# Gate and up by seven block products in place of eight, in a fused mixing and feed-forward kernel

**Trace summary.** How to read it: one execution, slowest core, us unless ns; L and a number is a source line. 1 busy time by engine, 2 the same in 40 slices (tenths; PEclk the granted TensorE clock), 3 DMA queues, 4 the chain that set the end, 5 groups by cost and what they waited for, 6 DMA issues and landing times.

```text
span 1048.5 us, 15562 instructions
## 1 busy us (share of the span) xinstructions
PE 1019.8 (97%) x4744; PEld 470.7 (45%) x4744; DVE 621.1 (59%) x1136; ACT 280.7 (27%) x440; POOL 144.3 (14%) x133
## 2 busy tenths in 40 slices
PE   4689999999999999999999999999999999999998
PEld 4434444444444444444444444444444444444443
DVE  5969655656655656555556565565665555655434
ACT  5564222222122222222222222222212222222111
POOL 5344110011010011010111101001101001111000
PEclk9899999999999999999999999999999999999999
DMA  8320202011020200102020010201002020000012
GB/s 234 42 33 3 30 0 33 0 22 12 0 32 0 32 0 16 16 0 32 0 32 0 8 24 0 32 0 26 6 0 32 0 32 0 0 1 0 1 60 101
DMA packets 142803, 23.35 MB, mean 22 GB/s; under 512 B 138048, under 2 KB 138048, under 8 KB 142784
## 3 DMA queue, kind: packets, MB, share of 16 engines
q1 hardware_dynamic: 141840, 21.80, 12.0%
q10 hardware_dynamic: 432, 0.79, 0.2%
q0 software_dynamic: 512, 0.53, 0.2%
HBM read 18.89 MB, written 4.19 MB: 22 GB/s over the span
## 4 chain that ended last, share of the span: by engine, by line
PE 94%; DVE 2%; DMA 1%; POOL 1%; ACT 1%; issue 0%; DVEq 0%
PE bank L733 31%; PE bank L735 31%; PE bank L734 31%; POOL mix L317 1%; PE bank L718 1%; DMA who<-itok_B 1%; DMA mix<-L_cond_weights,row 1%; DVE w_row L514 0%; DVE codes L502 0%; DVE w_col L525 0%; DVE inter_lo L637 0%; DVE shifted L494 0%; DVE scale_now L506 0%; DVE mix_pair L562 0%; ACT h_full L409 0%
## 5 line engine op out<-in xcount | busy, mean ns | idle before, releaser
L733 PE MATMUL bank<-h_hi,w_hi 128*128 (+1 forms) x1024 | 389.1, 380 | 3.4 <-DVE h_lo L555 2.2
L734 PE MATMUL bank<-h_lo,w_hi 128*128 (+1 forms) x1024 | 389.1, 380 | 0.0
L735 PE MATMUL bank<-h_hi,w_lo 128*128 (+1 forms) x1024 | 388.9, 380 | 0.0
L632 DVE SCALAR_TENSOR_TENSOR inter<-gelu,inter_unit,bank 128x512 f32<-128x512 f32 x128 | 95.5, 746 | 341.6 <-PE bank L735 341.6
L325 POOL TENSOR_TENSOR w_lo<-w_col,w_hi 128x512 f32 (+1 forms) x96 | 111.5, 1162 | 800.1 <-ACT w_hi L395 800.0
L733 PE MATMUL bank<-w_hi,inter_hi 128*128 128x512 f16 (+1 forms) x512 | 194.8, 380 | 2.6 <-DVE inter_lo L637 2.6
L734 PE MATMUL bank<-w_lo,inter_hi 128*128 128x512 f16 (+1 forms) x512 | 194.6, 380 | 0.0
L735 PE MATMUL bank<-w_down_small,inter_lo 128*128 128x512 f16 (+1 forms) x512 | 194.6, 380 | 0.0
L443 ACT ACTIVATE gelu<-bank,gate_unit 128x512 f32<-128x512 f32 x128 | 87.8, 686 | 358.9 <-PE bank L735 358.9
L644 DVE SCALAR_TENSOR_TENSOR acc<-bank,down_unit,acc 128x512 f32 (+1 forms) x256 | 178.8, 740 | 2.0 <-PE bank L735 2.0
L457 ACT ACTIVATE inter_hi<-inter 128x512 f16<-128x512 f32 x128 | 80.5, 629 | 289.5 <-DVE inter L632 286.3
(11 more groups left out here) (51 smaller groups left out, 227.1 us busy)
## 6 DMA issues: line engine op xcount, KB each, us to landing
acc<-x SPq DMA_DIRECT2D x8, 512.0 KB, 5.9
packed<-L_ffn_gate_W_packed SPq DMA_DIRECT2D x64, 64.0 KB, 1.9
packed<-L_ffn_up_W_packed SPq DMA_DIRECT2D x64, 64.0 KB, 1.9
packed<-L_ffn_down_W_packed SPq DMA_DIRECT2D x64, 64.0 KB, 2.2
out<-acc SPq DMA_DIRECT2D x16, 256.0 KB, 2.1
scales<-L_ffn_gate_scales SPq DMA_DIRECT2D x64, 4.0 KB, 1.9
scales<-L_ffn_up_scales SPq DMA_DIRECT2D x64, 4.0 KB, 1.9
scales<-L_ffn_down_scales SPq DMA_DIRECT2D x64, 4.0 KB, 2.1
```

The costliest lines, as they stand in the source:

```text
L632: nc.vector.scalar_tensor_tensor(inter[:, c, :], gelu[:, c, :], inter_unit[:, :], up_ps[c], ALU.mult, ALU.mult).then_inc(inter_done, 1)
L733: nc.tensor.matmul(ps, a_hi, b_hi, start=(n == 0), stop=False)
L734: nc.tensor.matmul(ps, a_hi, b_lo, start=False, stop=False)
L735: last = nc.tensor.matmul(ps, a_lo, b_hi_for_lo, start=False, stop=(n == len(terms) - 1))
```

**Old kernel.**

| what | value |
|---|---|
| time, median of 3 (lowest to highest) | 1049.57 us (1048.93 to 1050.24) |
| profiled execution: its time, its span | 1050.26 us, 1048.5 us |
| PE busy | 1019.8 us, 97% of the span |
| DVE busy | 621.1 us, 59% |
| ACT busy | 280.7 us, 27% |
| POOL busy | 144.3 us, 14% |
| matmuls of 512 columns: gate and up, down | 3,072 and 1,536 |
| granted PE clock, share of full, over the span | 0.993 |
| PE in the chain that ended last | 94% of the span |

**Task.**

```python
h  = einsum('bct,bcd->bdt', x, cond_w[itok])       # 32 x 64 x 512, float32
xt = h.reshape(2048, 512)
Wg, Wu, Wd = (dequant_nvfp4(q, s) for q, s in ...)  # 4096 x 512, 4096 x 512, 512 x 4096
gate, up = xt @ Wg.T, xt @ Wu.T                     # 2048 x 4096 each
out = x + ((gelu_tanh(gate) * up) @ Wd.T).reshape(32, 64, 512)
```

**Change tried.** The weights of a kind (gate, up) are taken as 2 by 2 blocks: two row blocks of 128 by two halves of the contraction (256 each). The hidden layer is taken as 2 by 2 blocks: two halves of the contraction by two groups of 512 tokens. The four quarters of the result (two row blocks by two token groups) come from seven block products of sums and differences of the blocks. A unit is now 256 MLP rows by 1,024 tokens; there are 32 units, each pair of rows for the first half of the tokens and then for the second.

- PE: per unit 7 products for gate and 7 for up, 6 matmuls each, and 8 tiles of down for the unit before, 6 matmuls each, in the order of `PE_ORDER`. Gate and up hold three banks each, down has two (before it had four).
- DVE: per unit ten sums of a product in PSUM and a part in SBUF; the first product is copied to SBUF by ACT.
- POOL: four sums of weight blocks for each kind and chunk, low parts of seven operands, and the scaling of the codes, which DVE did (DVE still scales the first chunk's gate and up).
- Hidden layer: seven operands with high and low parts for each half of the tokens. The first half is made ahead of the first unit, the second half during the first two; its tiles are worked straight from `acc`.
- The loops over chunks are written out.

```diff
+A11, A12, A22, S1, S2, S3, S4 = range(7)
+B11, B21, B22, T4, T1, T2, T3 = range(7)
+FACTORS = {1: (A11, B11), 2: (A12, B21), 3: (S4, B22), 4: (A22, T4), 5: (S1, T1), 6: (S2, T2), 7: (S3, T3)}
+X, V, Z = range(3)
+BANK_OF = {1: X, 2: X, 6: V, 7: V, 4: V, 5: Z, 3: Z}
+OPENS = (1, 6, 5)
...
+PE_ORDER = ((GATE, 1), (GATE, 6), (UP, 1), 0, (UP, 6), (GATE, 5), 1, (GATE, 7), (UP, 5), 2, (UP, 7),
+            (GATE, 2), 3, (GATE, 4), (UP, 2), 4, (UP, 4), (GATE, 3), 5, (UP, 3), 6, 7)
...
+        def down_bank(k):
+            return bank[:, 6 + k % 2, :]
...
+            def scale(i, kind, c):
...
+                nc.gpsimd.tensor_tensor(
+                    w_row[:, c, :].rearrange("p (b i t) -> p t b i", t=2, i=HP),
+                    codes[:, :, c * 256:(c + 1) * 256].bitcast(F16).rearrange("p t (b i) -> p t b i", i=HP),
+                    scale_now[:, kind, c * 16:(c + 1) * 16].unsqueeze(1).unsqueeze(3).to_broadcast([P, 2, 16, HP]),
+                    ALU.mult).then_inc(w_row_done, 1)
...
+            def sums(i, kind):
...
+                nc.gpsimd.tensor_tensor(s[0], a2[:, 0:2], a2[:, 2:4], ALU.add).then_inc(w_sum_done, 1)
+                nc.gpsimd.tensor_tensor(s[2], a1[:, 0:2], a2[:, 0:2], ALU.subtract).then_inc(w_sum_done, 1)
+                pool.wait_ge(w_sum_done, done + 1)
+                nc.gpsimd.tensor_tensor(s[1], s[0], a1[:, 0:2], ALU.subtract).then_inc(w_sum_done, 1)
+                pool.wait_ge(w_sum_done, done + 3)
+                nc.gpsimd.tensor_tensor(s[3], a1[:, 2:4], s[1], ALU.subtract).then_inc(w_sum_done, 1)
...
+            def keep_product(u, kind):
+                act.wait_ge(product_done, product(u, kind, 1))
...
+                nc.scalar.activation(part[:, kind, 0, :], product_bank(kind, 1), ACT.Copy).then_inc(kept_done, 1)
...
+            def differences(j):
...
+                nc.vector.tensor_tensor(t_stage[1], b22, b12, ALU.subtract).then_inc(t_done, 1)
+                nc.vector.tensor_tensor(b12, b12, b11, ALU.subtract).then_inc(t_done, 1)
+                dve.wait_ge(t_done, 4 * j + 2)
+                nc.vector.tensor_tensor(t_stage[0], b22, b12, ALU.subtract).then_inc(t_done, 1)
...
+            def hidden_lo(which):
+                dve.wait_ge(h_hi_done, operand(0, which))
+                nc.vector.scalar_tensor_tensor(
+                    hidden[:, 0, 1, which], b_operand(0, which, 0), h_factor[:, 0:1], hidden[:, 0, 0, which],
+                    ALU.mult, ALU.subtract).then_inc(h_lo_done, 1)
...
+            def sum_of(u, what, kind):
+                at = {"U2": 1, "U3": 2, "C22": 2, "C21": 0, "C12": 1}[what]
+                n = {"U2": 6, "U3": 7, "C22": 5, "C21": 4, "C12": 3}[what]
+                other = {"U2": 0, "U3": 0, "C22": 2, "C21": 0, "C12": 1}[what]
+                dve.wait_ge(product_done, product(u, kind, n))
...
+                nc.vector.tensor_tensor(part[:, kind, at, :], product_bank(kind, n), part[:, kind, other, :],
+                                        ALU.add).then_inc(sum_done, 1)
...
+            for u in range(UNITS):
+                i = u // 2 + 1
+                more = i < PAIRS
+                even = u % 2 == 0
+                sum_of(u, "U2", GATE)
...
+                elif more and even:
+                    shift(i, GATE, 0)
+                elif more:
+                    turn(i, UP, 0)
+                if u:
+                    add_down(u - 1, 0)
+                sum_of(u, "U2", UP)
...
+                elif more and even:
+                    shift(i, GATE, 1)
+                elif more:
+                    turn(i, UP, 1)
+                if u:
+                    add_down(u - 1, 1)
+                sum_of(u, "U3", GATE)
+                sum_of(u, "C22", GATE)
+                if more and even:
+                    mask(i, GATE)
+                elif more:
+                    shift(i, DOWN, 0)
+                if u:
+                    add_down(u - 1, 2)
...
+                sum_of(u, "U3", UP)
+                sum_of(u, "C22", UP)
+                if more and even:
+                    shift(i, UP, 0)
+                elif more:
+                    shift(i, DOWN, 1)
+                inter(u, C22)
+                if u:
+                    add_down(u - 1, 3)
...
+                inter_lo(u, C22)
...
+                sum_of(u, "C21", GATE)
+                if more and even:
+                    turn(i, GATE, 0)
+                elif more:
+                    mask(i, DOWN)
+                inter(u, C11)
+                if u:
+                    add_down(u - 1, 4)
...
+                if more and even:
+                    turn(i, GATE, 1)
+                elif more:
+                    turn(i, DOWN, 0)
+                inter_lo(u, C11)
...
+                sum_of(u, "C21", UP)
+                inter(u, C21)
+                sum_of(u, "C12", GATE)
+                inter_lo(u, C21)
+                if u:
+                    add_down(u - 1, 5)
+                if more and even:
+                    shift(i, UP, 1)
+                elif more:
+                    turn(i, DOWN, 1)
+                sum_of(u, "C12", UP)
+                inter(u, C12)
+                if u:
+                    add_down(u - 1, 6)
+                if more and even:
+                    mask(i, UP)
...
+                inter_lo(u, C12)
+                if u:
+                    add_down(u - 1, 7)
...
+            def multiply(u, kind, n):
+                i, j = u // 2, u % 2
+                a, b = FACTORS[n]
+                if n == 1 and u:
+                    pe.wait_ge(gelu_done if kind == GATE else inter_done, quad(u - 1, C11))
+                if n == 6 and u:
+                    pe.wait_ge(sum_done, summed(u - 1, "C21", kind))
+                if n == 5 and u:
+                    pe.wait_ge(sum_done, summed(u - 1, "C12", kind))
+                if n == 7:
+                    pe.wait_ge(sum_done, summed(u, "U2", kind))
+                if n == 2:
+                    pe.wait_ge(kept_done, 2 * u + kind + 1)
+                if n == 4:
+                    pe.wait_ge(sum_done, summed(u, "U3", kind))
+                if n == 3:
+                    pe.wait_ge(sum_done, summed(u, "C22", kind))
+                if j == 0 and n in (1, 6, 4):
...
+            def down(u, k):
...
+                quads = (C11, C21) if k < 4 else (C12, C22)
+                if k % 4 == 0:
+                    pe.wait_ge(inter_lo_done, quad(u, C21 if k < 4 else C12))
+                if TILES * u + k >= 2:
+                    pe.wait_ge(acc_done, TILES * u + k - 1)
+                tokens = slice(k % 4 * P, (k % 4 + 1) * P)
+                thrice(down_bank(k),
+                       [(split[:, 0, u % 2, q, tokens], split[:, 1, u % 2, q, tokens],
+                         w_down[:, i % 2, 0, c], w_down[:, i % 2, 1, c], w_down[:, i % 2, 2, c])
+                        for c, q in enumerate(quads)], True).then_inc(tile_done, 1)
...
+            for u in range(UNITS):
+                for what in PE_ORDER:
+                    if type(what) is tuple:
+                        multiply(u, *what)
+                    elif u:
...
+            for k in range(TILES):
+                down(UNITS - 1, k)
```

More of the change, by code:

```diff
@@ L85, in build @@
         acc = sb("acc", [P, TT, H], F32)
[L86 to L104, removed]
+        hidden = sb("hidden", [P, 2, 2, OPERANDS, 2, N], F16)
+        w_hi = sb("w_hi", [P, 2, 2, OPERANDS, 2, P], F16)
+        w_lo = sb("w_lo", [P, 2, 2, OPERANDS, 2, P], F16)
+        w_down = sb("w_down", [P, 2, 3, 2, H], F16)
+        split = sb("split", [P, 2, 2, QUADS, N], F16)
+        packed = sb("packed", [P, 3, N], I32)
+        scales = sb("scales", [P, 3, 32], F32)
+        scale_now = sb("scale_now", [P, 3, 32], F32)
+        shifted = sb("shifted", [P, 2, N], I32)
+        codes = sb("codes", [P, 2, N], U16)
+        w_row = sb("w_row", [P, 2, N], F32)
+        w_col = sb("w_col", [P, 4, N], F32)
+        w_sum = sb("w_sum", [P, 4, 2, P], F32)
+        part = sb("part", [P, 2, 3, N], F32)
+        first = sb("first", [P, N], F32)
+        h_full = sb("h_full", [P, KC, 2 * N], F32)
         w_max = sb("w_max", [P, 3], F32)
@@ L239, in in_blocks, with product @@
[L239 to L248, removed]
+        x_tok = x.rearrange("(t b) c h -> t (b c) h", b=2)
+        out_tok = out.rearrange("(t b) c h -> t (b c) h", b=2)
+        def product(u, kind, n):
+            return PRODUCTS * u + PRODUCT[kind, n] + 1
@@ new lines, in summed, with quad, operand, half @@
+        def summed(u, what, kind):
+            return SUMS * u + SUM[what, kind] + 1
+        def quad(u, q):
+            return QUADS * u + q + 1
+        def operand(j, which):
+            return OPERANDS * j + SPLIT[which] + 1
+        def half(i, kind, stage):
+            return 8 * i + 3 * kind + stage
+        def piece(i, kind, c):
+            return 6 * i + 2 * kind + c
+        def col(i, kind, c):
+            return w_col[:, piece(i, kind, c) % 4, :]
```

(227 more changed lines are left out.)

770 lines of the change are left out of this document (331 added, 439 removed).

**Estimate beforehand.** The prediction took TensorE to bound the kernel past its start and stay the limit. From 1050 us it took 83 for dropped matmuls and added 6 for waits, giving 973 us, 8 in 10 between 958 and 1,002.

**After the run.** The edit saved 2.8% of the run time.

The changed kernel takes 1019.73 us (four runs, 1018.31 to 1020.05) beside 1049.25 us before (four runs, 1048.61 to 1050.24): 0.9715 of the time, 95% interval 0.9698 to 0.9732. The forecast was 973 us. The profiled execution took 1020.05 us with a span of 1018.1 us.

The account below looks back on a forecast made before the run.

Parts of the forecast that it names:

- The saving: Gate and up on TensorE: 132 matmuls a unit instead of 144, 384 fewer over 32 units, at 0.216 us saving 83 us.
- The steady cost: TensorE waiting for VectorE, near 90% busy with two banks for down: 0.2 us a unit, 6 us in all.
- single terms: VectorE's work per unit: ten sums about 0.74 us each, four gated products 3.0, three transposes 2.1; all work 25 of 28.5 us.
- The feared case: VectorE's queue, held by ordered waits and GpSimd's traffic, needs 31.5 us a unit: about 1,070 us; slower given 0.05.
- The start: Start and first two units: gate begins after half the tokens, preparation falls into those units; about even, up to 15 us worse.

**Why the prediction was wrong.**

The direction was right, the size was not: 973 us was forecast with 958 to 1,002 as the range, and 1019.7 us was measured.

**The saving, right.** The forecast took 384 matmuls fewer at 0.216 us as 83 us. The changed kernel's matmuls run 0.2157 us apart through the steady part, with PE busy 397.8 of 400 us: 384 x 0.2157 = 82.8 us are saved.

**The steady cost, right.** The forecast gave 0.2 us a unit, 6 us in all, to TensorE waiting for VectorE. From 180 us on it waits 7.0 us, 0.5 us at a time, once in two units, for VectorE's add to acc to free one of the two banks of down: the same cause. VectorE is busy for 82% of the steady part, where nearly 90% was forecast. Its single terms were off both ways: the sums cost 0.69 us each where 0.74 was taken, the transposes 0.96 where 0.71 was, and three of the four products of gate and up 0.99 where 0.75 was. The feared case, VectorE setting the pace of the whole run at about 1,070 us, did not come.

**The start, wrong, and this is the step that failed.** The forecast put the start and the first two units at about even, up to 15 us worse, so at nothing in its sum, and priced no chain for it. They cost 45 us more: the first product comes 5.1 us later, 15.1 us of mixing matmuls and the like stand behind it, waits there grew by 20.8 us and matmuls at the slow clock by 4.4 us.

**The main cause of the measured outcome:** of the 83 us, 34 go to preparing the second half of the tokens while the first two units run. Without that preparation, all else kept, the kernel took 985.8 us in place of 1019.7. With only the mixing matmuls of the second half put back it took 995.6, so 10 us are the mixing and 24 us the chain of factor, scaling, differences and splits: 19 us of TensorE's waits and 4 us of its matmuls at the slow clock behind them.

Why it is so dear: before, mixing, maximum and factor were done once for all tokens, ahead of the first product. Now they come twice, and the second time has only one unit (84 matmuls of gate and up, 18 us) to hide under and ends late in it, since the largest value needs the last mixing tile. The forecast counted the work that moves and not this chain's length: the last mixing tile ends at 78.9 us, the first operand is complete at 97.0 us and the seventh at 115.7 us.

It also doesn't come off one wait at a time. With the second unit reading operands that were there already, and all preparation kept, the time stayed at 1020.2 us: TensorE met a wait of 12.7 us for a sum and one of 7.1 us for the add to acc, and resumed at 122.9 us instead of 122.35. In the order of the queues the differences stand ahead of VectorE's sums, the operands' high parts ahead of ScalarE's copy of the product that this sum needs, and on GpSimd seven low parts (2.1 us and more each) ahead of the weights for which VectorE's queue then waited 9.8 us. With the low parts made on VectorE the wait of 6.4 us for the add vanished, the two waits for operands grew from 13.7 to 18.2 us, and the kernel gained 4 us (1015.5), more of it from matmuls that no longer ran at the slow clock (3.3 us in the traces) than from waits (2.0).

The other 11 us of the 45 are the first half's own start: the first product 5 us later, waits about 5 us longer and 1 us at the slow clock, as the kernel without the second half's preparation still shows. Half of the tokens does not halve the start: VectorE had each partition's largest value at 38.5 us in both kernels, though of half as many tokens in the changed one. There VectorE, busy for 19.7 of the 20 us from 20 to 40 us, has the first weights to unpack, and then four differences and seven low parts of 1,024 columns to make, where its share before was two low parts of 512. Up to the second product, four of these eleven took 1.7 to 3.0 us beside GpSimd's work on weights, where the like with GpSimd idle take 1.2 to 1.3: 3.7 us in all, whose price in the kernel's time was not measured by itself. Taking the factor ahead of the differences moved the first product from 47.4 to 43.1 us and the second, which needs a difference, only from 52.0 to 51.6: the time stayed at 1019.3 us.

The slow clock, 8.2 us in the changed kernel and 3.8 before, went with the long waits: 4.8 us remained without the second half's preparation, 3.8 with its mixing put back and 4.9 with the low parts on VectorE. No run varied it alone.

**What to carry to other kernels.**

When a change cuts the work of a saturated engine, the steady part can pay as counted, as here, but what must be there before the steady part has to be priced as a chain, from its last input to its first consumer, not as busy time. Splitting a preparation in two hides the second part only if that chain is shorter than the work it hides under. If one wait of such a stretch is taken away and the time stays, look at when the waiting engine goes on, not at the wait: the same moment means that another queue holds it.

**What the runs showed of the hardware.**

VectorE's instructions with both inputs in SBUF last longer while GpSimd runs one, and here one with a single input, the shift of the codes, did too: 0.42 us at 502.97 us with GpSimd idle, 0.71 us at 514.71 us beside it. The product of gelu and up with both in SBUF, in the timeline of the changed kernel (start us, us):

```profile
503.30 0.74 DVE L733 SCALAR_TENSOR_TENSOR part<-part,inter_unit 128x512 f32<-128x512 f32 x1
...
511.07 1.11 DVE L733 SCALAR_TENSOR_TENSOR part<-part,inter_unit 128x512 f32<-128x512 f32 x1
...
515.35 0.68 DVE L720 TENSOR_TENSOR part<-bank,part 128x512 f32<-128x512 f32 x1
516.13 1.83 DVE L733 SCALAR_TENSOR_TENSOR part<-part,inter_unit 128x512 f32<-128x512 f32 x1
```

and GpSimd's instructions around them, from the same timeline:

```profile
500.06 2.07 POOL L318 TENSOR_TENSOR w_row<-codes,scale_now 128x512 f32<-128x512 f16 x2 [12.00 <-DVE scale_now L613]
509.88 1.08 POOL L334 TENSOR_TENSOR w_sum<-w_col 128x256 f32<-128x256 f32 x1 [7.75 <-DVE w_col L639]
510.91 0.73 POOL L335 TENSOR_TENSOR w_sum<-w_col 128x256 f32<-128x256 f32 x1
...
515.11 2.30 POOL L351 TENSOR_TENSOR w_lo<-w_sum,w_hi 128x1024 f16<-128x1024 f32 x1
```

With GpSimd idle it takes 0.74 us; started within GpSimd's instruction of 515.11 to 517.41 us it takes 1.83 us and ends behind it. The sum that started at 515.35, which reads one input from PSUM, took its usual 0.68 us. The Trainium skill, page "SBUF — State Buffer", section "SBUF: two separate sides", says that VectorE and GpSimd share a pair of ports under an exclusive lock, and that a VectorE instruction with two SBUF inputs needs it against a GpSimd one that reads SBUF. The trace agrees: the mean of this product is 0.99 us in the steady part, that of the sums from PSUM 0.69 with a longest of 0.70. In the steady part the longer instructions cost TensorE nothing that the trace shows beyond the 0.5 us in two units.

Ahead of the second unit two of them stood in the chain. A scaling of the weights' scales, with one tensor input, took 2.10 us beside GpSimd's first low part (94.47 to 97.00 us), and the last difference took 3.14 us beside two others (104.32 to 107.46 us). In the kernel with the low parts on VectorE, where GpSimd was idle at these points, they took 0.23 and 1.22 us:

```profile
95.21 0.23 DVE L610 TENSOR_SCALAR scale_now<-scales,w_factor 128x32 f32<-128x32 f32 x1
...
104.08 1.22 DVE L689 TENSOR_TENSOR h_full<-h_full,split 128x1024 f32<-128x1024 f32 x1
```

What these 3.8 us cost the kernel no run here takes apart.

Two smaller ones: the transposes of gate and up weights, which now read every fourth element, take 1.09 us where those of down, which read in order, take 0.70. And behind its waits of 9.5, 4.1 and 6.4 us TensorE's matmuls started 0.43 us apart, the pace of 1.2 GHz, before they went back to the 0.2157 of 2.4 GHz; the granted clock was 0.75 of full from 80 to 100 us and 0.91 from 100 to 120.
